# A Gram bank's diagonal, V's low parts and the turned h in another order

**Trace summary.** One profiled execution on the slowest core, in us unless ns is written; L12 is line 12 of the kernel. 1 busy time (PEld: TensorE's weight loads), 2 busy tenths in 40 slices (PEclk: granted clock), 3 DMA queues, 4 the chain that ended last, 5 costly groups with the idle time before them and its releaser, 6 DMA issues.

```text
span 828.5 us, 12282 instructions
## 1 busy us (share of the span) xinstructions
PE 779.8 (94%) x3617; PEld 634.7 (77%) x3617; DVE 583.4 (70%) x1558; ACT 477.0 (58%) x993; POOL 207.9 (25%) x265
## 2 busy tenths in 40 slices
PE   9998999999899999989999998999999899999995
PEld 8886877778687777868777786877778687777874
DVE  4836768687676868667586876858687685867666
ACT  4765665647466564746646474674746466474352
POOL 1000240413314032331403233050333305033533
PEclk9999999999999999999999999999999999999999
DMA  8226045351544535154452515445251554625102
GB/s 279 52 51 164 2 115 153 78 158 40 147 112 114 152 69 159 39 139 127 112 154 58 155 53 138 128 101 165 48 160 58 119 147 91 175 39 163 65 1 103
DMA packets 97538, 90.72 MB, mean 109 GB/s; under 512 B 6128, under 2 KB 69872, under 8 KB 97520
## 3 DMA queue, kind: packets, MB, share of 16 engines
q1 hardware_dynamic: 97232, 89.97, 40.6%
q10 hardware_dynamic: 288, 0.52, 0.2%
HBM read 57.93 MB, written 32.54 MB: 109 GB/s over the span
## 4 chain that ended last, share of the span: by engine, by line
PE 70%; ACT 12%; DVE 11%; issue 4%; DMA 1%; POOL 1%; DVEq 0%; SPq 0%; POOLq 0%
PE ring L304 33%; PE ring L376 11%; PE gram L304 6%; PE ring L378 5%; ACT x_in L613 4%; PE gram L376 4%; PE gram L378 4%; ACT q_sb L649 3%; ACT h1s_hi L633 2%; DVE x_in L850 2%; DVE h1s_lo L990 2%; PE gram L406 2%; PE gram L336 2%; PE gram L437 2%; ACT kernels L667 2%
## 5 line engine op out<-in xcount | busy, mean ns | idle before, releaser
L304 PE MATMUL gram<-turns 128*128 128x512 f32 x512 | 164.3, 392 | 0.0
L585 ACT ACTIVATE turns<-ring 128x512 fp32r<-128x512 f32 x102 | 60.9, 599 | 120.9 <-PE ring L378 112.5
L304 PEld LDWEIGHTS gram<-turns 128*128 128x128 f32 x512 | 96.2, 188 | 19.5
L304 PE MATMUL ring<-w_vo_hi,turns 128*128 128x512 f32 x256 | 101.3, 396 | 0.0
L304 PE MATMUL ring<-w_vo_half,turns 128*128 128x512 f32 x256 | 99.8, 390 | 0.0
L304 PE MATMUL ring<-w_vo_lo,turns 128*128 128x512 f32 x256 | 99.8, 390 | 0.0
L304 PE MATMUL gram<-y_low,turns 128*128 128x512 f32 x256 | 99.7, 389 | 0.0
L1233 POOL TENSOR_SCALAR c_less_mean<-c_sum_x 128x4 f32<-128x4 f32 x15 | 3.6, 242 | 354.7 <-ACT x_in L622 331.9
L819 DVE TENSOR_TENSOR v_lo<-ring,v_hi 128x512 fp32r<-128x512 f32 x64 | 44.1, 689 | 60.1 <-ACT v_hi L585 60.1
L819 DVE TENSOR_TENSOR y_low<-ring,turns 128x512 fp32r<-128x512 f32 x102 | 68.5, 686 | 22.5 <-ACT turns L585 20.0
L1246 POOL TENSOR_TENSOR x<-x,bias_b 128x512 f32<-128x512 f32 x60 | 75.7, 1294 | 3.9 <-DVE c_fac_l L913 3.9
(11 more groups left out here) (216 smaller groups left out, 1823.0 us busy)
## 6 DMA issues: line engine op xcount, KB each, us to landing
x_in<-in_x SPq DMA_DIRECT2D x68, 256.0 KB, 4.7
spilled<-x_in SPq DMA_DIRECT2D x60, 256.0 KB, 4.6
turns<-spilled SPq DMA_DIRECT2D x60, 256.0 KB, 4.1
x<-in_x SPq DMA_DIRECT2D x60, 256.0 KB, 5.7
out<-x SPq DMA_DIRECT2D x58, 256.0 KB, 2.1
squares<-row_of SPq DMA_DIRECT2D x15, 256.0 KB, 3.8
kernels<-in_w_lang_t SPq DMA_DIRECT2D x2, 512.0 KB, 4.8
x<-in_w_grav_t SPq DMA_DIRECT2D x2, 512.0 KB, 6.7
```

Source lines behind the costliest of these rows:

```text
L304: mm = pe.matmul(dst, lhs(a, t), rhs(b, t), start=(t == 0 and (a, b) == passes[0]), stop=(t == terms - 1 and (a, b) == passes[-1]))
L585: act.activation(dst, src, ACT.Copy).then_inc(S[done], 1)
```

**Old kernel.**

| | before |
|---|---|
| median of three runs | 830.77 us (828.84 to 831.54) |
| profiled execution, time | 830.53 us |
| its span | 828.5 us |
| TensorE busy | 779.8 us (94%) |
| VectorE busy | 583.4 us (70%) |
| ScalarE busy | 477.0 us (58%) |
| GpSimd busy | 207.9 us (25%) |
| one middle pair, 454.28 to 502.92 us | 48.64 us, TensorE busy 46.23, VectorE 35.14, ScalarE 28.68 |
| granted TensorE clock in that stretch | 1.00 |

**Task.**

```python
# x: (32, 256, 512); adj: (256, 256); weights 512 x 512
h = relu(layernorm(x))
z_l, z_g, v = h @ W_lang.T, h @ W_grav.T, h @ W_V.T
zn = z_l / max(norm(z_l), EPS)
A_l = max(zn @ zn.T, 0) * not_eye
sq = sum(z_g * z_g)
d2 = max(sq + sq.T - 2 * z_g @ z_g.T, 0)
A_g = exp(-d2 / (2 * sigma**2)) * not_eye
K_l, K_g = row_stochastic(A_l * adj), row_stochastic(A_g * adj)
K = w_l * K_l + (1 - w_l) * K_g           # w_l = sigmoid(gate_logit)
x = x + (K @ v) @ W_O.T
h1 = relu(layernorm(x))
out = x + adj.T @ h1 + bias               # einsum('bnf,nm->bmf'), for each batch
```

**Patch.** On VectorE the diagonal of the last of a pair's four Gram banks is summed ahead of the first cosine mask and of the last low part of h1; on ScalarE the copy of that bank comes ahead of the first clamp. VectorE's two Gauss sums and V's low parts 1 and 2 change order with the rests of the next pair's h: rests 0 and 1 come behind V's low part 2, and rests 2 and 3 go into the next pair's split of Y. ScalarE takes V's high part 1 and the first scaling of K_g (scale_g 0) ahead of the halving of h 0 and 1, and that scaling leaves the next pair's split of Y. On the queue of transfers all four blocks of turned h are loaded ahead of the norms' way out to memory and back.

```diff
--- before.py
+++ after.py
@@ -235,19 +235,18 @@
                                  ).then_inc(S[f"spilled_{a}"], 16)
                 after(sp, "mm_q", C, p - 1, C)
                 for a in range(C):
-                    if a == 2:
-                        after(sp, "rn_turned", 1, p - 1, 1)
-                        for quarter in range(C):
-                            sp.dma_start(row_of[:, quarter * Q:(quarter + 1) * Q],
-                                         rn_turned[quarter * Q:quarter * Q + C, :]).then_inc(S["rows_out"], 16)
-                    if a == 3:
-                        after(sp, "rows_out", 16 * C, p - 1, 16 * C)
-                        standing_alone(sp)
-                        after(sp, "kl_sum", C, p - 2, C)
-                        sp.dma_start(rn_rows[:], row_of.rearrange("c r -> (c r)").unsqueeze(0).broadcast_to([P, C * P])
-                                     ).then_inc(S["rows_in"], 16)
                     after(sp, f"spilled_{a}", 16, p - 1, 16)
                     sp.dma_start(f(hT_of[par][1])[:, :, a * P:(a + 1) * P], spilled[a]).then_inc(S[f"moved_{a}"], 16)
+
+            def move_norms(p):
+                after(sp, "rn_turned", 1, p, 1)
+                for a in range(C):
+                    sp.dma_start(row_of[:, a * Q:(a + 1) * Q], rn_turned[a * Q:a * Q + C, :]).then_inc(S["rows_out"], 16)
+                after(sp, "rows_out", 16 * C, p, 16 * C)
+                standing_alone(sp)
+                after(sp, "kl_sum", C, p - 1, C)
+                sp.dma_start(rn_rows[:], row_of.rearrange("c r -> (c r)").unsqueeze(0).broadcast_to([P, C * P])
+                             ).then_inc(S["rows_in"], 16)
 
             by_rows = lambda w: w.rearrange("(c r) e -> r c e", r=P)
             for kind, w in ((L, w_lang_t), (G, w_grav_t)):
@@ -276,6 +275,7 @@
                 if not first:
                     load_rows(p - 1)
                 move_blocks(p + 1, 1 - par)
+                move_norms(p)
                 if not first:
                     for c in range(C):
                         store(p - 1, c)
@@ -737,9 +737,7 @@
 
             def kernel_and_y(p, par):
                 q = p - 1
-                split_y(p, par, L, (0,))
-                scale_g(q, 0)
-                split_y(p, par, L, (1,))
+                split_y(p, par, L, (0, 1))
                 scale_g(q, 1)
                 split_y(p, par, L, (2, 3))
                 split_y(p, par, G, (0, 1, 2))
@@ -761,18 +759,16 @@
                     normalise_h1(p - 1, (1,))
                     normalise_h(p + 1, (3,))
                     copy_q(p, (2,))
-                    normalise_h1(p - 1, (2,))
-                    clamp_distance(p, 0)
-                    normalise_h1(p - 1, (3,))
+                    normalise_h1(p - 1, (2, 3))
                     copy_q(p, (3,))
-                if first:
-                    clamp_distance(p, 0)
+                clamp_distance(p, 0)
                 gauss(p, 0)
                 split_hi(p, "mm_v", "v_lo", v[0], "v_hi", (0,))
                 clamp_distance(p, 1)
                 gauss(p, 1)
+                split_hi(p, "mm_v", "v_lo", v[0], "v_hi", (1,))
+                scale_g(p, 0)
                 halve(p + 1, 1 - par, (0, 1))
-                split_hi(p, "mm_v", "v_lo", v[0], "v_hi", (1,))
                 split_hi(p, "mm_v", "v_lo", v[0], "v_hi", (2,))
                 halve(p + 1, 1 - par, (2, 3) if first else (2,))
                 split_hi(p, "mm_v", "v_lo", v[0], "v_hi", (3,))
@@ -1106,7 +1102,9 @@
 
             def kernel_and_y(p, par):
                 q = p - 1
-                split_y(p, par, L, (0, 1))
+                split_y(p, par, L, (0,))
+                twice_rest(p, par, (2, 3))
+                split_y(p, par, L, (1,))
                 mix(q, 0)
                 split_y(p, par, L, (2,))
                 mix(q, 1)
@@ -1136,9 +1134,9 @@
                     turn_blocks(p + 1, (3,))
                     split_h1(q, (2,))
                     cosine_norms(p, 0)
+                    squared_norms(p, (3,))
                     mask_cosine(p, 0)
                     split_h1(q, (3,))
-                    squared_norms(p, (3,))
                 if first:
                     squared_norms(p, range(C))
                     cosine_norms(p, 0)
@@ -1147,17 +1145,14 @@
                 split_lo(p, "v_hi", "v_lo", v, "v_lo", (0,))
                 mask_cosine(p, 1)
                 turn_norms(p)
+                sum_gauss(p, 0)
                 split_lo(p, "v_hi", "v_lo", v, "v_lo", (1,))
-                sum_gauss(p, 0)
+                sum_gauss(p, 1)
+                split_lo(p, "v_hi", "v_lo", v, "v_lo", (2,))
                 twice_rest(p + 1, 1 - par, (0, 1))
-                split_lo(p, "v_hi", "v_lo", v, "v_lo", (2,))
-                sum_gauss(p, 1)
                 split_lo(p, "v_hi", "v_lo", v, "v_lo", (3,))
                 if not first:
-                    finish(q, (0, 1))
-                twice_rest(p + 1, 1 - par, (2, 3))
-                if not first:
-                    finish(q, (2, 3))
+                    finish(q)
                 sum_cosine(p)
                 factor_l(p)
 
```

**After the run.** The edit saved 4.7% of the run time.

The kernel after took 791.54 us, median of four runs (790.88 to 792.1), against 830.79 us before: a ratio of 0.9531, 95% interval 0.9513 to 0.9549.

A forecast was written before the change was run, and what follows sets the result against it. The prediction took TensorE to bound the steady pairs, busy 46.23 of 48.64 us, with two waits left. Removing both gave 14 x (1.67 + 0.75) = 33.9 us off, about 1 us given back: 798 us, range 793.5 to 809.

The forecast's parts named there:

- the mirror waits for a matter of order: Second mirror of the Gram banks: reading the last bank's diagonal earlier removes TensorE's 1.67 us wait in 14 middle pairs.
- some 1.2 us to spare: Second mirror: ScalarE's copy ends near 451.3 us, before TensorE arrives at about 452.6 us.
- the wait for V's last low part goes: Convolution in middle pairs: the low part ends about 1.3 us before it, removing 0.75 us in each of 14 pairs.
- sum of the middle pairs: Mirror and convolution waits removed in 14 middle pairs: 14 x (1.67 + 0.75) = 33.9 us off.
- whether the norms would come too late: Queue of transfers: the norms come later by about 3 us but land before VectorE's cosine sums.
- about 1 us given back: Whole kernel: about 1 us of the 33.9 us saving was allowed to be lost again.
- two rests that went into the split of Y: Next pair's split of Y: about 1.29 us of rests added, the split at most 0.5 us later, inside slack.
- the strongest way to slower: Turn of K held up by rests in Y's split and late norms: 18 us, nothing saved, 849 us; slower chance 0.04.

**Why the direction and the middle pairs came out, and the time fell below the range.**

The main cause of the gain is that the diagonal of the last Gram bank is summed, and the bank copied, earlier, so that TensorE no longer waits for the copy at the second mirror. With that part alone the kernel took 805.89 us against 830.21 us: 24.3 us of the 39.2. With V's low parts, sums and rests reordered as well, and only the transfers in their old order, it took 796.81 us: another 9.1 us. The new order of the transfers gives the last 5.3 us, to 791.54 us (3.5 us between the spans of the profiled executions). The three make 38.7 us and not 39.2 us, as the kernel before took 830.79 us beside the kernel after.

1. **Right: the mirror waits for a matter of order.** The prediction held that the bank's product ends at about 449.9 us while its diagonal is read at 453.24 us, and that reading it first removes the wait in each of the 14 middle pairs. It does: the row of 24.9 us in 16 waits fell to 1.4 us in 2. The forecast of some 1.2 us to spare held too: the copy ended at 429.86 us and the mirror began at 431.13 us.

2. **Wrong: that the wait for V's last low part goes.** The step forecast that this low part would come 1.3 us ahead of its convolution. It came late: 0.58 us of wait stayed in each pair (0.75 us before). The step had no term for GpSimd. Moved earlier, the first Gauss sum runs while GpSimd adds the bias, and three of its steps took 1.50, 1.13 and 1.01 us in place of 0.42, 0.17 and 0.23 us. ScalarE's scaling waits for that sum (2.21 us), V's high part waits behind the scaling and the halving, V's last low part behind these and the two rests, and TensorE behind that. With GpSimd's additions held until both sums were done, the steps were back at 0.42, 0.17 and 0.23 us and the kernel took 780.96 us. The Trainium skill, "SBUF — State Buffer", section "SBUF: two separate sides", says that VectorE and GpSimd share one pair of ports, which a GpSimd instruction, or a VectorE instruction in a two-port mode or with two inputs in SBUF against a GpSimd one that reads SBUF, holds as a lock to its end while the other is blocked. The trace fits that, though no run shows in which mode the steps ran: the step of 1.13 us ended at 436.46 us, as GpSimd's fourth addition began at 436.41 us, and the step of 1.01 us at 437.71 us, as the additions ended at 437.69 us, while the reciprocal between the two took 0.17 us as elsewhere. The kernel before already had the effect in one step of the same sum, which took 1.11 us while GpSimd's additions ran until 461.35 us:

```profile
460.51 1.11 DVE L945 CUSTOM_DVE_ANT_0 kernels<-kernels,mask 128x256 f32<-128x256 f32 x1
```

3. **The sum of the middle pairs came out all the same, by luck: two errors cancel.** Forecast was 14 x (1.67 + 0.75) = 33.9 us; measured are 14 x 2.43 = 34.0 us. The idle rows count from the modelled end of a matmul, 0.39 us after its start, while matmuls follow each other every 0.23 us. From start to start the mirror's wait cost 2.06 - 0.23 = 1.83 us and 0.06 us behind it, not 1.67 us; and the second convolution was held up as well (0.41 us from start to start) with no idle row at all. The four convolutions took 4.99 us before, 4.55 us after, and 3.74 us with GpSimd's additions held back: V's waits cost 1.25 us a pair and not 0.75 us, and 0.44 us of it came off. So the gain of a pair is 1.89 us from the mirror and 0.44 us from V, and 0.1 us that is not told apart. TensorE's busy time in a middle pair fell with the waits, from 46.23 us of 48.64 us to 45.66 us of 46.24 us: part of what looked busy was standing still.

4. **Missed: the first pair, which is the step that took the time below the range.** The sum put the new order of the transfers at nothing; it only asked whether the norms would come too late, and they did not. The loads of turned h acted elsewhere. In a middle pair four convolutions (4.99 us) stand between V and the next Y, in the first pair none. There the fourth load, queued behind the norms' way out and back, went out at 70.40 us, landed 6.42 us later (the quickest of the four took 3.2 us; why this one was slow stays open) and let ScalarE halve the block at 76.85 us. TensorE stood 3.08 us and came back at a granted clock of 0.51. The wait itself was a row of the trace before (the second pair's first Y product behind ScalarE's halving: 3.1 us, once). The Trainium skill, "TensorE: Matmul & The Clock Gate", section "What's actually happening", says that the clock is gated by how busy TensorE has been; the trace agrees, as the clock was 1.00 until the wait and 0.51 behind it. From start to start the wait cost 77.53 - 74.06 - 0.23 = 3.24 us; the first two banks of Y took 2.30 and 1.93 us where a middle pair takes 1.15 and 1.36 us, another 1.7 us. The kernel after loses 0.6 us there, so 4.4 us are saved, and the second pair's Gram products start 4.3 us sooner. With the old order of the transfers put back alone the kernel took 796.81 us, with 46.23 us a pair as with the new order, so this is a one-off; 3.8 us of the 4.4 us went with it.

5. **Wrong: about 1 us given back.** Nothing was. The two rests that went into the split of Y and the later norms moved nothing on TensorE's path (the norms were back at 442.1 us, and VectorE's cosine sums began at 445.61 us), so the strongest way to slower, 849 us, had no part in it. The range ended at 793.5 us because it was drawn around a sum without the first pair's 4.3 us. These and the 1 us make 5.3 of the 6.5 us between 798 and 791.54 us; the rest is not told apart.

**What to carry to other kernels.**

Read every wait of the engine that bounds the kernel, the single ones at the first and last stage too, and ask of each part of a change which of them it touches: a part that does nothing in the steady state can still be worth 4 to 5 us at the beginning. Count a stop of TensorE from start to start of its instructions: one that is short enough, as the 0.41 us at the second convolution, leaves no idle row at all. Before a VectorE step is moved earlier, look at what GpSimd does at that time: holding GpSimd's additions back gave another 10.6 us here.

**What was not expected of the hardware.**

VectorE steps on 128x2 elements took 1.13 and 1.01 us in place of 0.17 and 0.23 us beside GpSimd's additions of 128x512 elements, more than the 0.69 us of a low part of 128x512 elements, while a reciprocal of 128x2 elements between them kept its 0.17 us. Rests on 128x512 elements met the same: 2.42 us for two in place of 1.28 us, and once 3.52 us, when the additions were moved onto them. And one wait of 3.1 us of TensorE cost another 1.7 us in the matmuls behind it, at a granted clock of 0.51 and then 0.75.
